# Folding a key block of the probabilities with an accumulating DMA ahead of the row sums of the second layer

### What is the reference?

```python
q = (xn @ Wq.T).reshape(b, n, 16, 64).transpose(0, 2, 1, 3) * 16.0
k, v = kv[..., :64], kv[..., 64:]                # kv = xn @ Wkv.T, one head
q, k = l2norm(q) * 4.0, l2norm(k) * 4.0
sim = jnp.einsum('bhid,bjd->bhij', q, k)
sim = jnp.where(causal_mask, max_neg, sim)       # key j > query i is masked
attn = softmax(sim, axis=-1)
out = jnp.einsum('bhij,bjd->bhid', attn, v)      # then @ Wout.T, layernorm
```

### What does the change do?

For pairs 0 to 3, once `values1` has read the probabilities, GpSimd issues a DMA that adds key block 1 (384 queries of each of two heads, 128 partitions, float32: 384 KB) onto the columns of queries 128 to 511 of key block 0. The DMA for pair n - 3 is issued in iteration n (3 to 6), behind the masking of pair n, and each waits until the one before it has landed. The row sums of these pairs leave out key block 1, and wait for the DMAs of both their pairs. The row sums are now issued in iterations 5, 6 and 7, in the order of pairs 0 and 1, pairs 4 and 5, pairs 2 and 3; those of pairs 6 and 7 stay where they were. The probabilities have six buffers in place of four. The two more lie in memory that two tensors of the first layer held, and the tensor of the query parts moves.

```diff
-QB, PB = 3, 4
+QB, PB = 3, 6
+N_FOLD = 4
...
-        sel = sb("sel", [P, G, 4, HG, 4, D0], F32R)
...
-        rows = sb("rows", [P, H0, T], F32R)
...
+        with nc.sbuf_tensor("sel", [P, G, 4, HG, 4, D0], F32R) as sel, nc.sbuf_tensor("rows", [P, H0, T], F32R) as rows:
+            pass
+        q_parts = sb("q_parts", [P, 2 * QB, T], F32R)
+        late = sb("late", [P, 2, 2560])
...
-        probs1 = arena[:, 0:10240].rearrange("p (n t) -> p n t", n=PB)
+        probs1 = [arena[:, n * 2560:n * 2560 + 2560] for n in range(4)] + [late[:, n] for n in range(2)]
+
+        def probs_of(n, j):
+
+            at, many, step, skip = ((1536, 512, 512, 0), (512, 384, 512, 0), (0, 256, 256, 0), (512, 128, 512, 384))[j]
+            return probs1[n % PB][:, at:at + 2 * step].rearrange("p (c t) -> p c t", c=2)[:, :, skip:skip + many]
...
+                    if m < N_FOLD // 2:
+                        pe.wait_ge(s["folded"].sem, s["folded"].at(b, 32 * (m + 1)))
+                    for j in (0, 2, 3) if m < N_FOLD // 2 else range(NT):
...
-                        if n % 2 == 0:
-                            sums1(n // 2 - 1)
+                        if n in (5, 6, 7):
+                            sums1((0, 2, 1)[n - 5])
...
+                def fold(n):
+
+                    pool.wait_ge(s["o_full"].sem, s["O"].filled(b, ("o", n)))
+                    if n:
+                        pool.wait_ge(s["folded"].sem, s["folded"].at(b, 16 * n))
+                    apart(pool)
+                    pool.dma_start(probs_of(n, 0)[:, :, P:T], probs_of(n, 1),
+                                   accum_op=ALU.add).then_inc(s["folded"].sem, s["folded"].add(16))
...
+                    if 0 <= n - 3 < N_FOLD:
+                        fold(n - 3)
...
-                        act.wait_ge(s["pv"].sem, s["pv"].at(b, max(n // 2 - 1, 0)))
+                        act.wait_ge(s["pv"].sem, s["pv"].at(b, 1 if n >= PB else 0))
```

More of the change, by code:

```diff
@@ L99 @@
              e_full=10, e_free=9, own=17, var=1, veps=1, rstd=1,
-             sums=6, lens=6, q_lo=8, h1=3, masked=24, pv=4, g_free=2, inverted=1, fin=1, stored=16)
+             sums=6, lens=6, q_lo=8, h1=3, masked=24, pv=4, g_free=2, inverted=1, fin=1, stored=16,
+             folded=16 * N_FOLD)
 CREDITED = dict(q_lo=1, q_free=1, o_free=1, l_free=1, s_free=1, m_free=1, w_free=1, e_free=1, g_free=1, sums=1, h1=1, r_free=1, added=1, stored=1, pv=1,
@@ L365, in two_layers @@
         k_nat = k_nat_sb[:].rearrange("p (i r d) -> p i r d", i=NT, r=2)
-        q_hi, q_lo = rows[:, 0:QB, :], rows[:, QB:2 * QB, :]
+        q_hi, q_lo = q_parts[:, 0:QB, :], q_parts[:, QB:2 * QB, :]
         kf, kn = (arena[:, at:at + 256].rearrange("p (i d) -> p i d", i=NT) for at in (15360, 15616))
@@ L831, in p_of @@
                     at += c * (256 if j == 2 else 512)
-                    return probs1[:, n % PB, at:at + many]
+                    return probs1[n % PB][:, at:at + many]
                 def values1(n):
@@ L846, in sums1 @@
                         pe.wait_ge(s["g_free"].sem, s["g_free"].at(b, 0))
-                    for j in range(NT):
+                    if m < N_FOLD // 2:
+                        pe.wait_ge(s["folded"].sem, s["folded"].at(b, 32 * (m + 1)))
+                    for j in (0, 2, 3) if m < N_FOLD // 2 else range(NT):
                         for h in range(HG):
@@ L1248, in attend @@
                     SR[name].restart()
+                def fold(n):
[5 more added lines that the diff above has]
+                                   accum_op=ALU.add).then_inc(s["folded"].sem, s["folded"].add(16))
+                s["folded"].restart()
                 for n in range(NP):
@@ L1252, in attend @@
                         q_length(s, n + 1, b)
-                    p = probs1[:, n % PB]
+                    p = probs1[n % PB]
                     for third, ring in enumerate((s["M"], s["S"], s["W"])):
@@ L1479, in exp_of @@
                     if third == 0:
-                        act.wait_ge(s["pv"].sem, s["pv"].at(b, max(n // 2 - 1, 0)))
-                    dst, src = probs1[:, n % PB, at:at + many], ring.slot(("probs", n, third))[:]
+                        act.wait_ge(s["pv"].sem, s["pv"].at(b, 1 if n >= PB else 0))
+                    dst, src = probs1[n % PB][:, at:at + many], ring.slot(("probs", n, third))[:]
                     if third == 1:
```

### What did one profiled run look like?

One profiled execution on the slowest core, in us unless ns is written; L12 is line 12 of the kernel. 1 busy time (PEld: TensorE's weight loads), 2 busy tenths in 40 slices (PEclk: granted clock), 3 DMA queues, 4 the chain that ended last, 5 costly groups with the idle time before them and its releaser, 6 DMA issues.

```text
span 1252.5 us, 26850 instructions
## 1 busy us (share of the span) xinstructions
PE 1163.5 (93%) x8795; PEld 794.3 (63%) x8795; DVE 875.1 (70%) x2425; ACT 668.0 (53%) x1290; POOL 446.4 (36%) x659
## 2 busy tenths in 40 slices
PE   5999999999999998896699998999989999999996
PEld 3656666565656654896566657666676666766765
DVE  7888888888888895564466657666576575765744
ACT  2766676767666655453452644625535355353540
POOL 5222212122222311663362543635426345263330
PEclk8999999999999998898799999999999999999998
DMA  3311112020101000222000000000000000000000
GB/s 88 102 44 44 56 26 56 26 73 18 27 18 26 23 13 1 56 67 52 1 11 1 17 0 8 8 0 15 2 8 8 0 13 4 8 8 0 9 1 9
DMA packets 35012, 29.71 MB, mean 24 GB/s; under 512 B 6528, under 2 KB 27520, under 8 KB 34944
## 3 DMA queue, kind: packets, MB, share of 16 engines
q1 hardware_dynamic: 32640, 24.15, 7.1%
q0 software_dynamic: 2304, 4.72, 1.7%
HBM read 13.72 MB, written 6.75 MB: 16 GB/s over the span
## 4 chain that ended last, share of the span: by engine, by line
PE 33%; issue 10%; DVE 3%; ACT 3%; POOL 1%; ACTq 0%; DVEq 0%; POOLq 0%
PE pair L487 11%; PE ring_a L487 9%; PE gather L487 8%; PE ring_d L487 4%; PE pair L491 2%; ACT arena L1485 2%; POOL q_len L1235 1%; DVE rows L1969 1%; DVE stats L1524 0%; PE ring_a L491 0%; DVE arena L2046 0%; ACT arena L1472 0%; ACT rows L1473 0%; POOL klen L1241 0%; DVE m_cols L2032 0%
## 5 line engine op out<-in xcount | busy, mean ns | idle before, releaser
L1328 ACT ACTIVATE arena<-ring_a 128x384 f32<-128x384 f32 (+1 forms) x512 | 253.6, 550 | 148.4 <-PE ring_a L487 148.2
L1485 ACT ACTIVATE arena<-ring_a 128x1024 f32<-128x1024 f32 x128 | 131.8, 1030 | 160.4 <-PE ring_a L487 160.4
L1089 POOL TENSOR_SCALAR_AFFINE_SELECT arena<-arena 128x512 f32<-128x512 f32 x128 | 82.8, 647 | 367.3 <-ACT arena L1328 367.1
L487 PE MATMUL ring_a<-q_max,rows 128*128 128x384 f32 (+1 forms) x512 | 197.7, 390 | 2.2 <-DVE q_max L1634 1.8
L1620 DVE CUSTOM_DVE_ANT_0 arena<-pair,arena 128x384 bf16<-128x384 f32 (+1 forms) x269 | 161.3, 614 | 23.7 <-PE pair L487 19.1
L1235 POOL TENSOR_TENSOR q_len<-q_sum,exponents 128x8 f32<-128x8 f32 x64 | 105.2, 1644 | 140.6 <-DVE q_sum L1950 140.6
L487 PE MATMUL pair<-arena,v_aug 128*64 128x512 f32 (+3 forms) x1024 | 150.2, 438 | 4.0 <-ACT arena L1485 3.5
L487 PE MATMUL ring_a<-rows,k_rows 64*128 64x384 f32 (+2 forms) x1152 | 125.6, 341 | 14.8 <-DVE rows L1969 13.9
L487 PE MATMUL ring_a<-arena,v_aug 128*32 128x384 f32 (+1 forms) x1024 | 124.1, 556 | 1.6 <-POOL arena L1089 0.6
L487 PEld LDWEIGHTS pair<-arena,v_aug 128*64 128x64 f32 x1024 | 68.4, 136 | 85.4 <-issue 68.0
L1263 POOL TENSOR_SCALAR_AFFINE_SELECT arena<-arena 128x256 f32<-128x256 f32 x256 | 95.6, 404 | 56.2 <-ACT arena L1485 56.2
(11 more groups left out here) (266 smaller groups left out, 2151.4 us busy)
## 6 DMA issues: line engine op xcount, KB each, us to landing
rows<-k_rows SPq DMA_DIRECT2D x128, 64.0 KB, 2.0
arena<-in_w SPq DMA_DIRECT2D x16, 256.0 KB, 2.8
slots_y<-arena SPq DMA_DIRECT2D x39, 64.0 KB, 1.8
x_all<-in_x SPq DMA_DIRECT2D x8, 256.0 KB, 4.1
tokens_x<-xn SPq DMA_DIRECT2D x8, 256.0 KB, 3.1
out<-o_t SPq DMA_DIRECT2D x8, 256.0 KB, 2.3
arena<-tokens_x,tokens_now POOLq DMA_INDIRECT x40, 2.7
wq_sb<-in_wq_t SPq DMA_DIRECT2D x1, 512.0 KB, 5.1
```

The lines of the kernel that those rows point to most:

```text
L487: return pe.matmul(out, lhs, rhs, start=start, stop=stop, skip_group_check=True)
L1089: pool.affine_select(out=v, in_=v, compare_op=ALU.is_ge, fill=0.0, base=0, pattern=[[0, HG], [1 if late else -1, P]], channel_multiplier=- ...
L1328: act.activation(probs[:, t % NT, h, 0:many], A.slot(("cols", c))[:, 0:many], ACT.Exp).then_inc(A.free.sem, A.free.add(1))
L1485: act.activation(dst, src, ACT.Exp).then_inc(ring.free.sem, ring.free.add(1))
```

### How fast was the old version?

| | |
|---|---|
| median of 3 runs | 1251.02 us (1250.19 to 1254.75) |
| the profiled execution | 1254.43 us, its span 1252.5 us |
| TensorE busy | 1163.5 us (93%) |
| VectorE, ScalarE, GpSimd busy | 875.1, 668.0, 446.4 us |
| mean granted TensorE clock | 0.977 |

### What was expected?

The prediction took TensorE to be the bound where the change acts: 1251 us, less 11 us for shorter row sums, plus 4 us of waiting for DMAs, gives 1244 us, range 1238 to 1265 us.

### Did it help?

The kernel needs nearly the same time, 0.46% less.

| | before | after |
|---|---|---|
| median | 1251.03 us (17 runs, 1249.76 to 1257.65) | 1246.88 us (17 runs, 1242.20 to 1253.88) |
| ratio after / before | | 0.9954, 95% interval 0.9937 to 0.9971 |
| the profiled execution, its span | 1254.43 us, 1252.5 us | 1250.76 us, 1249.0 us |
| TensorE, VectorE, ScalarE, GpSimd busy | 1163.5, 875.1, 668.0, 446.4 us | 1155.6, 875.2, 668.0, 486.9 us |
| one sequence of the second layer | 79.23 us | 78.64 us |

The account below looks back on a forecast made before the run.

Parts of the forecast that it names:

- likeliest outcome: For the whole kernel: faster by over 0.5%, chance 0.47, against 0.27 for within 0.5% and 0.26 for slower.
- TensorE is the bound: From row sums to scores TensorE's groups follow without a gap, so what leaves TensorE there leaves the time.
- 0.69 us for each sum: Key block 1 is 384 of 1280 columns of a 2.29 us row sum; 16 shortened sums save 11 us.
- the new places of the sums add no work: Moving the row sums to iterations 5, 6 and 7 was claimed to add nothing to the time.
- A DMA length of 4.4 us: Pair 1's adding DMA was taken as 4.4 us long, with 3.9 us available before TensorE must wait.
- a wait of TensorE for it of 0.5 us a sequence: In each of 8 sequences TensorE waits 0.5 us for the DMA of pair 1, 4 us in all.
- a slope from plain transfers: For DMA length: 0.0074 us a KB, from 64 KB and 512 KB transfers; at most 2.4 us more, up to 5.0 us.
- The way to the other side: Adding makes the DMA 7 us long; TensorE waits 3.1 us a sequence, GpSimd adds about 1 us: +22 us, 1273 us.
- the DMAs of pairs 2 and 3 have more room: Only pair 1's DMA was called tight; those of pairs 2 and 3 have more time before use.
- GpSimd has idle time for the issues: GpSimd, which issues four DMAs of 384 KB a sequence, was said to have idle time for issuing them.

### Why was the prediction right, and which of its terms was missing?

The prediction was 1244 us, within 1238 to 1265 us; 1246.88 us was measured. The direction held. Its likeliest outcome, faster by over 0.5% (chance 0.47), did not come by either measure, 0.33% by the medians and 0.46% by the ratio, though the ratio's interval reaches to 0.63%. The main cause of what was measured: TensorE bounds the second layer, and 16 row sums became 0.65 us shorter, 10.4 us in all. A little over half of it was given back: by TensorE's wait for the DMA (0.41 to 0.53 us in each of 8 sequences, 3.8 us), by the new places of the row sums (about 1.4 us), and by 0.05 us a sequence more of waiting at the output projection (0.4 us).

- That TensorE is the bound, so that matmuls removed there come off the time: right. With the DMAs left out and key block 1 in no row sum of pairs 0 to 3, a sequence took 78.08 us; with the new order alone it took 79.40 us. The difference, 1.3 us, is the two shortened sums.
- 0.69 us for each sum, 11 us in all, worked out from the share of columns: nearly right. A shortened sum takes 1.64 us in place of 2.29 us, so 0.65 us, 10.4 us in all.
- That the new places of the sums add no work: this step failed. With the new order and the six buffers, but no DMAs and nothing shortened, a sequence took 79.40 us against 79.23 us before. Nearly all of it is the row sum that now parts the last two value products: 2 x 2.31 us in place of one run of 4.46 us. With that sum moved behind both, they took 4.46 us again.
- A DMA length of 4.4 us, and a wait of TensorE for it of 0.5 us a sequence, ahead of the first row sum: right, 4.4 us and 0.47 us in the mean. That the size fitted so well is in part luck: a slope from plain transfers that was thought too steep was set against an unknown price of the adding, and two errors of unknown size can't be counted on to cancel. By that slope alone, 5.0 us, the wait would have been 1.1 us and the gain mostly gone. The way to the other side, a DMA made 7 us long by the adding, did not come: the longest of the 32 took 4.6 us. The stated range, up to 1265 us, did not hold the 1273 us that the prediction gave for it.
- That the DMAs of pairs 2 and 3 have more room: right, the row sum of pairs 2 and 3 starts without a wait for them.
- That GpSimd has idle time for the issues: right for the place that the change chose, and no further. With each DMA one iteration earlier the wait for it vanished and the kernel took 1257.57 us, because GpSimd reached the lengths by which q is normalized 1.1 us later, VectorE's operation on them took 0.8 us longer, and TensorE waited 1.77 us for the PSUM bank of a projection of q. With each DMA issued ahead of the zeroing (masks) of its iteration, about 1.4 us earlier, the wait vanished too, and waits at two projections, 0.3 us at one and 0.4 or 1.0 us at the other, took its place (1247.83 us).

The sum by measured terms: 1251.0 - 10.4 + 3.8 + 1.4 + 0.4 = 1246.2 us. For one sequence it closes to 0.1 us: 1.3 - 0.48 - 0.17 - 0.05 = 0.6 us, and 0.59 us was measured. What is left to 1246.9 us is within the uncertainty of the ratio (0.9937 to 0.9971, about 2 us each way).

What stays open: nothing here removed the wait for the DMA without a new wait elsewhere. That the DMAs cost this wait was shown by leaving them out, which saves 0.56 us a sequence: 0.48 us is the wait at the row sum, in the mean of six sequences, and 0.05 us is at the output projection. There VectorE waits for the q lengths from GpSimd 0.39 us with the DMAs and 0.34 us without; why GpSimd has them later was not traced.

### What carries over to other kernels?

Work moved from the bounding engine to a DMA is worth its full busy time only if the DMA's landing is early enough; take the time from the start of its issue (here 4.4 us for 384 KB) and lay it beside the first use. Before moving an issue earlier to hide it, look at what else runs on the issuing engine and its neighbours in that stretch: a 1.2 us issue in the wrong place brought new waits of 0.7 to 1.8 us a sequence for the 0.46 us wait that it removed. And a group of matmuls set between two alike groups has a price beside its own length (here 0.16 us).

### What did the runs show of the hardware?

- An accumulating DMA inside SBUF, 384 KB, kept GpSimd busy for 1.2 us and landed 4.4 us after the start of the issue (4.4 to 4.6 us over the 32 of the changed kernel).
- A VectorE tensor_scalar of 8 columns, begun 0.06 to 0.33 us after the start of such an issue, took 0.67 to 0.80 us in 14 cases of 24 and 0.53 to 0.58 us in three (the issues ahead of the masks); in these 17 it ended 0.85 to 0.90 us after the issue began, wherever it had started. In the other seven, all at the third DMA of a sequence, it took 0.17 us inside an issue of the same length, so standing beside an issue is not enough to make it long. In the changed kernel, where the issues lie elsewhere, its longest of 64 was 0.37 us and its median 0.25 us. With the issues one iteration earlier it took 1.07 or 1.08 us once in seven of the eight sequences, beside the masks, which was not explained. The Trainium skill (SBUF — State Buffer, "Who interferes with whom") says that tensor_scalar can enter a mode that takes the port pair shared with GpSimd, that this is an exclusive lock, and that the second to come blocks until the first is done. The 17 long cases fit a block, the seven short ones do not, and no run here changed the operation's mode to prove it.
- With the issues ahead of the masks, a VectorE tensor_tensor with both operands in SBUF (128x512) took 1.20 to 1.23 us beside GpSimd's masks, in seven sequences of seven; in the changed kernel it took 0.68 us, beside the issue of a DMA.
- An accumulating DMA can only be issued from GpSimd, by the Trainium skill (DMA: Bandwidth & Descriptors, "SWDGE vs HWDGE vs iDMA"). No run here tried another engine.
- Two like groups of narrow matmuls in one run are shorter than the same groups apart: 4.46 against 4.62 us for two value products, 3.79 against 3.93 us for two row sums.
- The granted clock fell to 0.5 to 0.9 of full speed in some 10 us windows at the turns between the stages (0.91 in one profile and 0.60 in the other between 490 and 500 us), and with the same work ahead of it the second layer started anywhere from 607.9 to 615.0 us in the seven profiles. That the clock alone moved it was not shown. Inside the loop it was 1.00, and the time of a sequence there resolves differences of 0.1 us.
